# Fewer opening products, a later clearing and a new order in a planned two-layer kernel

### Which function is being tuned?

```python
x = x + 0.5 * ffn0(layernorm(x))          # W x + b + C (V x)
x = x + attn0(layernorm(x))               # its own layernorm, l2-normed q and k,
                                          # state = softmax(state k^T) v, two steps
x = x + 0.5 * ffn0(layernorm(x))
x = x + 0.5 * moe(layernorm(x))           # 8 experts, top 2, plus a shared one
x = x + attn1(layernorm(x))               # block mask, softmax, v
x = x + 0.5 * moe(layernorm(x))
```

### Which lines change?

The plan prices a warm-up product that begins before 6.9 us at 427 ns and not 222, lets TensorE begin at 1.05 us and not 0.4, and has other durations for the loads. The clearing of the buffers that are needed later (`zero`, on GpSimd) is a step that follows the first sequence's residual. The factors of the fold are issued on ScalarE's queue, between the identity and the first layer's weights. `LONELY`, by which a first score product may be put off to stand beside others, is 894 ns and not 463. `HURRY`, some 260 entries, is another table. `PATIENCE`, which is zero throughout, adds a tie rule to the choice.

```diff
-PE_START, QUIET = 400, 15000
+PE_START, QUIET = 1050, 15000
+COLD, COLD_UNTIL = 427, 6900
...
-LONELY = 463
+LONELY = 894
...
+PATIENCE = {"pe": 0, "act": 0, "dve": 0, "pool": 0, "sp": 0}
...
-    "load": (("sp", 1600),),
-    "weights 0": (("sp", 500),),
-    "weights 1": (("sp", 100),),
-    "weights 2": (("sp", 900),),
-    "weights 3": (("sp", 500),),
-    "weights 4": (("sp", 7000),),
+    "load": (("sp", 2600),),
+    "weights 0": (("sp", 100),),
+    "weights 1": (("sp", 400),),
+    "weights 2": (("sp", 1100),),
+    "weights 3": (("sp", 400),),
+    "weights 4": (("sp", 9000),),
...
 HURRY = {
...
 }
...
-                    rank = (start - hurry, -tail[node])
-                    if best is None or rank < best[0]:
-                        best = rank, node, engine, start
+                    choices[engine].append((start - hurry, -tail[node], node, start))
+                if choices[engine]:
+                    soon = min(c[0] for c in choices[engine]) + PATIENCE[engine]
+                    first, late, node, start = min((c for c in choices[engine] if c[0] <= soon), key=lambda c: (c[1], c[0]))
+                    if best is None or (first, late) < best[0]:
+                        best = (first, late), node, engine, start
...
-                took = WARM + WEIGHTS * (mode != "full")
+                took = (COLD if begin < COLD_UNTIL else WARM) + WEIGHTS * (mode != "full")
...
-    zero = t.step("zero")
+    zero = t.step("zero", after=[("p0_res", 0)])
...
-                for dst, source in loads[i] if i in (1, 3, 4) else ():
+                for dst, source in loads[i] if i in (3, 4) else ():
...
-            for i in (0, 2):
+            for i in (0, 1, 2):
                 for dst, source in loads[i]:
                     act.dma_start(dst, source).then_inc(loaded[i], 16)
```

More of the change, by code:

```diff
@@ L131 @@
 HURRY = {
[L132 to L158, removed]
@@ L159 @@
-    ('o_t', 0, 1): -5300, ('o_t', 1, 0): -23500, ('o_t', 1, 1): 17800, ('o_t',): -3100, ('o_y', 1, 1): 11800,
[47 rows of a table removed]
-    ('state', 0, 2): -11900, ('state', 0, 3): 19300, ('state', 1, 1): -54000, ('state', 1, 2): -1300,
-    ('state', 1, 3): 31000, ('state',): -18100, ('store',): -7000, ('tu', 'L1', 0): -42200,
[5 rows of a table removed]
-    ('turn', 'S2', 1, 1): -30300, ('turn', 'S2', 1, 2): -55000, ('turn', 'S2', 1, 3): 6900, ('turn',): -3200,
[7 rows of a table removed]
-    ('uts', 'S2', 1): -36400, ('uts', 'S2', 1, 0): -1600, ('uts', 'S2', 1, 3): 15500, ('uts',): 12100,
@@ L223 @@
-    ('we', 2): -1700, ('we', 3): -1100, ('we', 4): -85800, ('weights',): 18300, ('ze',): -2800,
+    ('di', 0, 0): 17900, ('di', 0, 1): 7200, ('di', 0, 2): 300, ('di', 0, 3): -38100, ('di', 1, 0): 500,
+    ('di', 1, 2): -40800, ('divide', 0, 0): -23300, ('divide', 0, 3): 11600, ('divide', 1, 0): 5500,
+    ('divide', 1, 1): 16900, ('divide', 1, 2): 200, ('divide', 1, 3): -5300, ('divide',): 5500,
+    ('ff', 0, 0): -31900, ('ff', 0, 1): 10400, ('ff', 1, 0): -55200, ('ff', 1, 1): -28100,
+    ('ffn_aggr', 0, 0): 2800, ('ffn_aggr', 1, 1): 1400, ('ffn_aggr',): -42700, ('ffn_bias', 0, 0): 86400,
@@ new lines @@
+    ('ffn_bias', 0, 1): -7400, ('ffn_bias', 1, 0): 100, ('ffn_bias', 1, 1): 42000, ('ffn_rest', 0, 1): 17100,
+    ('ffn_rest', 1, 1): -22300, ('ffn_rest',): -1300, ('ffn_stats', 0, 0): 1200, ('ffn_stats', 0, 1): 13300,
+    ('ffn_stats', 1, 0): -24600, ('ffn_stats', 1, 1): 12600, ('ffn_stats',): 29300, ('ffn_xt', 0, 0): 48300,
+    ('ffn_xt', 0, 1): -300, ('ffn_xt', 1, 1): 9200, ('ffn_xt',): -53100, ('ffn_y', 0, 0): 16700,
+    ('ffn_y', 0, 1): -69200, ('ffn_y', 1, 0): -500, ('ffn_y', 1, 1): -16100, ('ffn_y',): -98800,
@@ new lines @@
+    ('fo', 0): -10300, ('fold',): -8700, ('lo', 0): 35500, ('lo', 1): -21300, ('m_', 0, 0): 84600,
+    ('m_', 1, 0): 93500, ('m_', 1, 1): 4100, ('m_aggr', 0, 0): -25100, ('m_aggr', 0, 1): -8700,
+    ('m_aggr', 1, 0): -44500, ('m_aggr', 1, 1): 4900, ('m_aggr',): -20300, ('m_bc', 0, 0): 6800,
+    ('m_bc', 0, 1): 2600, ('m_bc', 1, 0): -6400, ('m_bc', 1, 1): -39900, ('m_bc',): -42600,
+    ('m_down', 0, 0): -300, ('m_down', 0, 1): 200, ('m_down', 1, 1): 5900, ('m_down',): -80900,
+    ('m_gt', 0, 1): 4300, ('m_gt', 1, 0): 12200, ('m_gt', 1, 1): 24500, ('m_gt',): 5100, ('m_gu', 0, 0): 100,
@@ new lines @@
+    ('m_gu', 0, 1): -225700, ('m_gu', 1, 1): 9600, ('m_gu',): -20000, ('m_index', 0, 1): -10900,
+    ('m_index', 1, 0): -9500, ('m_index', 1, 1): -32400, ('m_index',): 21100, ('m_logits', 0, 0): 1700,
+    ('m_logits', 0, 1): -1700, ('m_logits', 1, 0): 24800, ('m_pick', 0, 0): 31000, ('m_pick', 1, 0): -37300,
+    ('m_pick', 1, 1): -1800, ('m_pick',): -24100, ('m_probs', 0, 1): 3800, ('m_probs', 1, 0): 28200,
+    ('m_probs', 1, 1): -300, ('m_probs',): 3700, ('m_stats', 0, 0): -4900, ('m_stats', 0, 1): 900,
@@ new lines @@
+    ('m_stats', 1, 0): 23300, ('m_stats', 1, 1): 21400, ('m_stats',): 2000, ('m_up', 0, 0): -3100,
+    ('m_up', 0, 1): 100, ('m_up', 1, 0): -79700, ('m_up', 1, 1): -33800, ('m_up',): 14600, ('m_xe', 0, 0): 800,
+    ('m_xe', 0, 1): 1700, ('m_xe', 1, 0): 3500, ('m_xe', 1, 1): 5300, ('m_xe',): 400, ('m_xt', 0, 0): -3600,
+    ('m_xt', 0, 1): -1900, ('m_xt', 1, 0): -10900, ('m_xt', 1, 1): -14300, ('ma',): -10800,
+    ('o_', 0, 0): -13400, ('o_', 1, 0): 37600, ('o_', 1, 1): 1100, ('o_t', 0, 0): 5900, ('o_t', 0, 1): -1100,
@@ L224 @@
+    ('o_t', 1, 1): 3200, ('o_t',): 11200, ('o_y', 0, 0): -2400, ('o_y', 1, 0): -10200, ('o_y', 1, 1): 7400,
[48 rows of a table added]
+    ('state', 0, 0): -45700, ('state', 0, 1): -73700, ('state', 0, 2): -9400, ('state', 0, 3): 35400,
+    ('state', 1, 0): -200, ('state', 1, 1): -51600, ('state', 1, 2): 300, ('store',): 3400,
[14 rows of a table added]
 }
@@ L343, in close @@
             rows_from = []
+            choices = {engine: [] for engine in ready}
             for node in ready["pe"]:
```

### What does the profiler show before the change?

One profiled execution on the slowest core, in us unless ns is written; L12 is line 12 of the kernel. 1 busy time (PEld: TensorE's weight loads), 2 busy tenths in 40 slices (PEclk: granted clock), 3 DMA queues, 4 the chain that ended last, 5 costly groups with the idle time before them and its releaser, 6 DMA issues.

```text
span 412.3 us, 7090 instructions; the slowest of 8 cores (409.8 to 412.3 us)
## 1 busy us (share of the span) xinstructions
PE 398.6 (97%) x2544; PEld 203.9 (49%) x2544; DVE 312.1 (76%) x723; ACT 280.4 (68%) x558; POOL 104.1 (25%) x137
## 2 busy tenths in 40 slices
PE   8889999999999999999999999999999999999996
PEld 7674334434343443338553553385545534348546
DVE  3481899898788876897948999849898999354571
ACT  2349999899999989443498755307988777952220
POOL 8556520000000133330400234404000322224440
PEclk9999999999999999999999999999999999999999
DMA  6400000000000000500010004000100040000500
GB/s 134 159 1 2 1 2 0 2 1 2 2 0 2 0 2 2 154 0 2 5 25 1 2 2 154 0 2 9 22 2 1 2 150 6 2 0 3 178 0 27
DMA packets 9587, 10.91 MB, mean 26 GB/s; under 512 B 5529, under 2 KB 8249, under 8 KB 9426
## 3 DMA queue, kind: packets, MB, share of 16 engines
q1 hardware_dynamic: 9266, 10.14, 8.5%
q10 hardware_dynamic: 288, 0.33, 0.4%
HBM read 9.30 MB, written 0.57 MB: 24 GB/s over the span
## 4 chain that ended last, share of the span: by engine, by line
PE 69%; DVE 16%; DMA 5%; POOL 3%; ACT 3%; issue 2%; DVEq 0%; ACTq 0%; POOLq 0%
PE ps L1042 17%; PE ps L1114 12%; PE ps L1024 10%; PE ps L893 9%; PE ps L1133 7%; PE ps L1062 7%; DVE shift L1540 5%; DMA G<-gates_dram 4%; PE ps L887 3%; PE ps L900 2%; ACT probs L1239 1%; POOL xe L1790 1%; DVE qk L1421 1%; DMA gates_dram<-gT 1%; PE ps L950 1%
## 5 line engine op out<-in xcount | busy, mean ns | idle before, releaser
L1239 ACT ACTIVATE probs<-ps 128x512 f32<-128x512 f32 x384 | 203.8, 629 | 47.2 <-PE ps L1024 46.0
L1540 DVE TENSOR_REDUCE shift<-ps 128x1 f32<-128x512 f32 x256 | 161.6, 681 | 17.8 <-PE ps L1062 15.1
L1042 PE MATMUL ps<-probs,v 128*32 128x512 f32 x768 | 101.2, 604 | 1.2 <-ACT probs L1239 0.7
L1024 PE MATMUL ps<-qT,kT 32*128 32x512 f32 x384 | 92.6, 490 | 0.0
L1062 PE MATMUL ps<-kT,qT 32*128 32x512 f32 x256 | 73.7, 490 | 0.1
L1114 PE MATMUL ps<-xe,w_sb 128*128 128x512 f32 x144 | 68.4, 607 | 2.0 <-POOL xe L1790 1.8
L1024 PEld LDWEIGHTS ps<-qT,kT 32*128 32x128 f32 x384 | 38.3, 181 | 55.6 <-ACT probs L1239 30.7
L1790 POOL TENSOR_TENSOR xe<-xT_m,G 128x512 f32<-128x512 f32 x36 | 45.7, 1272 | 66.2 <-PE ps L1114 40.3
L1062 PEld LDWEIGHTS ps<-kT,qT 32*128 32x128 f32 x256 | 29.6, 181 | 39.2 <-issue 13.8
L1314 ACT ACTIVATE hid<-ps 128x512 f32<-128x512 f32 x36 | 21.7, 602 | 32.1 <-PE ps L1114 32.1
L1114 PEld LDWEIGHTS ps<-xe,w_sb 128*128 128x128 f32 x144 | 24.5, 189 | 32.6 <-issue 18.1
(11 more groups left out here) (173 smaller groups left out, 385.6 us busy)
## 6 DMA issues: line engine op xcount, KB each, us to landing
G<-gates_dram SPq DMA_DIRECT2D x8, 768.0 KB, 6.7
w_sb<-in_w SPq DMA_DIRECT2D x1, 1152.0 KB, 8.6
w_sb<-in_w SPq DMA_DIRECT2D x1, 576.0 KB, 9.7
v<-v_tok SPq DMA_DIRECT2D x32, 18.0 KB, 1.9
X<-in_x SPq DMA_DIRECT2D x2, 256.0 KB, 4.5
out<-X SPq DMA_DIRECT2D x2, 256.0 KB, 4.4
wqkv<-in_wqkv ACTq DMA_DIRECT2D x1, 192.0 KB, 5.0
wqkv<-in_wqkv SPq DMA_DIRECT2D x1, 192.0 KB, 4.4
```

What stands on the lines that cost most here:

```text
L1024: nc.tensor.matmul(bank, kT[b][rows, g * S + kc * P:g * S + (kc + 1) * P], qT[b][rows, g * S:(g + 1) * S], start=True, stop=True).then_inc ...
L1042: ins = nc.tensor.matmul(bank[ROWS * j:ROWS * (j + 1), :], v[:, at:at + ROWS], probs[:, n % QUADS, j, :], start=(kc == 0), stop=(kc == TC ...
L1239: nc.scalar.activation(probs[:, quad % QUADS, lane[key], :], side_bank(key), ACT.Exp).then_inc(sem["exp_done"], 1)
L1540: nc.vector.tensor_reduce(negative[:, tc, at:at + 1], side_bank(key), AX_X, ALU.max, negate=True).then_inc(sem["sm_read"], 1)
```

### What were the times without the change?

| what | before |
|---|---|
| time, median of 3 runs | 414.53 us (414.12 to 417.44) |
| profiled execution: its time / span of its slowest core | 414.11 us / 412.3 us |
| granted TensorE clock, all cores | 1.000 |
| TensorE busy | 398.6 us (97%) |
| VectorE, ScalarE, GpSimd busy | 312.1, 280.4, 104.1 us |
| warm-up products on the blank tile (L887), records | 164, of which 32 ahead of the first transposes |
| X, 256 KB: issue to landing | 4.5 us |
| fold factors (xT_b from in_ffn_vcT), 32 KB: issue to landing | 5.1 us, on SyncE's queue |

### What was expected?

The prediction took the start to be bound by TensorE's own queue, with warm-up products ahead of the first transposes. 414.5 us less a net 2.3 us, with nothing for the new order, gave 412.2 us, range 408.0 to 416.0.

### What happened to the run time?

Change in run time: +1.0%.

The changed kernel is slower by 1.0%: the ratio to the kernel before is 1.0102, with a 95% interval of 1.0072 to 1.0133.

What follows compares the result with a forecast made beforehand.

Steps and rivals of the forecast that it cites:

- a start 2.3 us shorter: At the start, net of gain and loss: the additions to X at 13.06 us come about 2.3 us earlier.
- a new order worth nothing: From 30 to 300 us, TensorE idle 4.53 us: reordering can win or lose part of that; nothing put for it.
- the next wait: GpSimd's first normalisation at 7.40 us: the clearing leaves GpSimd before it, else it would have waited there; no separate size.
- The gain of the shorter opening: TensorE's warm-up at the start: eight products end at 4.4 us, transposes near 4.7 us, 2.8 to 3.1 us off the path.
- the give-back: First four transposes and the folds behind them, if run at the slower warm-up pace: costs 0.4 to 0.8 us.
- The way to slower that was named: TensorE waits for free banks, 4.53 us idle doubles, start keeps 0.5 us: 418.5 us; slower by over 1% given 0.11.

### Why was the prediction wrong?

I forecast 412.2 us, from a start 2.3 us shorter and a new order worth nothing; the change measured 419.82 us, a ratio of 1.0102 to the kernel before.

**The main cause is the clearing on GpSimd, moved next to VectorE's norm.** The prediction counted only what the clearing leaves: GpSimd's time ahead of the first normalisation, which it called the next wait. It did not ask what stands beside the new place. There the maximum that opens the norm, a tensor by a scalar, took 2.38 to 3.04 us against 0.23 us, on every core and on the path to the first scores. Then TensorE idled 2.7 to 3.4 us and its clock was granted at 0.50, 1.2 GHz, for 3 to 14 us on all eight cores. From the additions to X to the first scores every core took 20.1 to 20.3 us instead of 16.8. With the clearing moved back alone the changed kernel took 415.75 us; with the clearing moved late alone the old kernel took 419.08 us against 414.6. That step failed, and it makes the loss by itself. What it was to gain did not come either: on the cores whose first transposes ran at full pace, 4.97 to 4.98 us lie between these and the additions to X in the changed kernel and with the clearing moved back alike, so the first normalisation was no wait there.

**The gain of the shorter opening was right as a mechanism and mis-sized in its price.** The prediction took 2.8 to 3.1 us off for eight products and gave 0.4 to 0.8 us back for work at a slower pace. Eight products took 3.78 us on core 7 and not 3.4, and the 0.44 us of the four transposes was only their share of the chain; by the timeline of the kernel before they took 0.60. Even so the first transposes did begin 1.8 to 2.8 us earlier, and the additions to X 1.8 to 2.7 us earlier on four cores (12.39 to 10.06 us on core 1). On the others the slower pace lasted longer than the transposes: on cores 5 and 7 for the whole opening, and on cores 0 and 6 it came back from 9 to 12 us, with the granted clock at 0.50. The additions came later than before on two cores (12.70 to 13.84 us on core 7): with an expected 10.4 us there (12.70 less 2.3), the give-back was 3.4 us more than the prediction's net had. Why some cores kept the slower pace and others did not, no run shows. The time is that of the slowest of eight cores, so the quick cores give nothing: with the clearing back in its place, 8 products took 415.75 us and 16 took 413.86, with runs that overlap. So the shorter opening did not pay; it cost 1.9 us in the median.

**The new order was taken as worth nothing, and that held.** The prediction gave no reason for nothing rather than some share of the 4.53 us of idle time, so this is luck. With the clearing and the 16 products put back, and the rest of the change kept, the kernel took 413.86 us, a ratio of 0.9991 (0.9973 to 1.0009).

**The way to slower that was named, TensorE waiting for free banks, is not what happened.** From the first scores to the end core 7 took 382.8 us before and 382.2 us after. Core 1 took 2.8 us more there, with its clock at 0.50 until 41 us behind the stop.

The Trainium skill, "SBUF — State Buffer", section "Who interferes with whom", says that GpSimd and VectorE share a pair of SBUF ports as a lock, that a `tensor_scalar` can enter a mode which needs it and a `tensor_reduce` on this chip never does, and that the one who comes second "fully blocks". The trace agrees: the `TENSOR_SCALAR` took 2.39 us beside the memsets, and the `TENSOR_REDUCE` its 0.69 us beside one. That the ports are the reason is what the Trainium skill states; the runs show that the neighbour is.

### What carries over to other kernels?

Work moved off one path has to be looked at beside its new neighbour on the other engine: a run of GpSimd memsets can stop a tensor-by-scalar operation of VectorE for its whole length (2.4 to 3 us here), and the same memsets can cost nothing beside additions from PSUM. A cut in TensorE's opening work has to be read on all cores, since the slowest sets the time: here, with the clearing in its old place, three cores of eight gained and the kernel was 1.9 us slower in the median than with 16 products. And a wait of a few microseconds ahead of TensorE is to be priced with the clock that falls behind it (2.7 to 3.4 us idle here, then 3 to 14 us at 0.50).

### What did the runs show of the hardware that was not expected?

How long the stopped operation waits differs. With the clearing moved late in the old kernel the maximum lasted from 21.48 to 24.51 us, through all six of a run, and ended as the run did (the last two begin at 23.29 us and take 1.14). The same section of the Trainium skill, "Who interferes with whom" of "SBUF — State Buffer", speaks of one whole instruction for which the pair is held; here the measurement is longer, a run of them.

The kernel before already has a small case of it, at the old place of the clearing. The fold has a tensor-by-scalar operation of the same size there (`cmat`). It took 0.22 to 2.16 us, depending on the core, and 0.19 to 0.20 us on all eight cores of the changed kernel, where no memset stands beside it. From the timelines of core 4 and of core 0:

```profile
4.98 2.16 DVE L1340 TENSOR_SCALAR cmat<-ident_weff 128x128 f32<-128x128 f32 x1
```

```profile
5.92 1.22 POOL L1662 MEMSET v<- 128x599 f32 x2
6.02 0.58 DVE L1340 TENSOR_SCALAR cmat<-ident_weff 128x128 f32<-128x128 f32 x1
```

On core 4 it lasted to the end of the run of memsets; on core 0 it ended at 6.60 us, 0.54 us ahead of it. So a stopped operation can also come through before the run is over, and what decides that is not shown. The stop was free there, since VectorE's next operation waited over 1.1 us for TensorE on both cores.

The half pace of an opening does not stand in the granted clock: core 7 of the changed kernel has 1.00 at 5 to 16 us, while four transposes there take 1.08 us and at 20.55 us 0.60. Only the durations show it. A fall later in the opening does stand there: cores 0 and 6 have 0.50 between 10 and 12 us.
